# Attention and mixture kernel on eight cores: late loads spread over later steps, query stacks issued by ScalarE

### What does this kernel compute?

```python
q = (layernorm(x) @ Wq + bq).reshape(B, N, 16, 16)     # x: 16 x 100 x 256
k = (y @ Wk + bk).reshape(B, M, 16, 16)                # y: 16 x 361 x 192
v = (y @ Wv + bv).reshape(B, M, 16, 16)
attn = softmax(einsum('bnhd,bmhd->bhnm', q, k) / 4)
out  = einsum('bhnm,bmhd->bnhd', attn, v).reshape(B, N, 256)
x = x + tanh(g) * (relu(out @ W1 + b1) @ W2 + b2)
# then a product-key expert layer (its batch norm needs all 16 batches), a second
# cross-attention, and the sum over 16 experts of x @ w1[e] @ w2[e]
```

### Which lines change?

The query stacks of batch b + 1 are issued by ScalarE in step b, three transfers at each of four places in its list. The context of the first three steps goes ahead of the key stacks. Four late loads move to later steps, one of them in pieces. On TensorE the transposes of x go ahead of the output transposes `nat`, and the query projection ahead of the transposes of `o`.

```diff
@@ sync engine, step b
-                        load_key_stacks(b + 1)
-                        next_context(b + 3)
-                        load_query_stacks(b + 1)
+                        if b <= 3:
+                            next_context(b + 3)
+                        load_key_stacks(b + 1)
+                        if b > 3:
+                            next_context(b + 3)
@@
-                    if b == 1:
+                    if b == 3:
                         sp.dma_start(xs[:, 8:B, :], x[8:B]...)            # 800 KB
-                    if b == 2:
+                    if b == 4:
                         load_context_weights(wlate, wstage_loaded[1], Wk1)
-                    if b == 3:
-                        bo1b, keys, gam, bet (nine small transfers)
+                    if b == 6:
+                        bo1b                                               # own semaphore
+                    if 7 <= b < 11:
+                        one quarter of keys
+                    if 11 <= b < 13:
+                        one half of gam and of bet
@@ GpSimd: gbo is made in step 9 instead of step 6
@@ ScalarE
+                def load_query_stacks(b, q):
+                    act.wait_ge(q_lo, b + 1)
+                    for a, part in enumerate((qhi, qlo, qhi)):
+                        act.dma_start(qstack[32 * a:32 * a + 32, b % 2, :, q, :, :].bitcast(F32),
+                                      part[32 * q:32 * q + 32, b % 2, :, :, :].bitcast(F32)).then_inc(stack_loaded[b % 2], 16)
@@ step b of ScalarE, for b < B - 1
                         drain_xT(b + 2)
+                        load_query_stacks(b + 1, 0)
                     ... drain of oT
                         drain_values(b + 2, 0)
                         round_queries(b + 2)
+                        load_query_stacks(b + 1, 1)
                     ... drain of hT
+                        load_query_stacks(b + 1, 2)
                         round_keys(b + 2, 0)
                         exponentials(b, 0)
                         drain_values(b + 2, 1)
+                        load_query_stacks(b + 1, 3)
                         exponentials(b, 1)
@@ step b of TensorE
+                    if project:
+                        transpose_x(b + 2)
                     if finish:
                         (nat: transposes of oTp)
-                    if project:
-                        transpose_x(b + 2)
                     ...
                         scores(b + 1, 1)
+                    if project:
+                        queries(b + 2)
                     if finish:
                         (oT: transposes of o)
-                    if project:
-                        queries(b + 2)
```

More of the change, by code:

```diff
@@ L122, in program @@
         first_loaded = sem("first_loaded"); loaded = sem("loaded"); x_loaded = sem("x_loaded"); ctx_loaded = sem("ctx_loaded"); e_loaded = [sem(f"e_loaded{i}") for i in range(2)]
-        late_loaded = sem("late_loaded"); pair_loaded = sem("pair_loaded"); own_loaded = sem("own_loaded"); mlp_loaded = sem("mlp_loaded"); rest_loaded = sem("rest_loaded")
+        late_loaded = sem("late_loaded"); bo1_loaded = sem("bo1_loaded"); pair_loaded = sem("pair_loaded"); own_loaded = sem("own_loaded"); mlp_loaded = sem("mlp_loaded"); rest_loaded = sem("rest_loaded")
         zeroed = sem("zeroed"); selected = sem("selected"); gates_ready = sem("gates_ready"); consts_ready = sem("consts_ready")
@@ L338, in _ @@
                             sp.wait_ge(st_full[h], stb(2, b - 1) + 1)
+                        if b <= 3:
+                            next_context(b + 3)
                         load_key_stacks(b + 1)
-                        next_context(b + 3)
-                        load_query_stacks(b + 1)
+                        if b > 3:
+                            next_context(b + 3)
                     if b in HOSTS and HOSTS.index(b) + 2 < B:
                         load_experts(HOSTS.index(b) + 2)
-                    if b == 1:
+                    if b == 3:
                         sp.dma_start(xs[:, 8:B, :], x[8:B].rearrange("b s d -> s b d")).then_inc(last_loaded, 16)
-                    if b == 2:
+                    if b == 4:
                         load_context_weights(wlate, wstage_loaded[1], Wk1)
-                    if b == 3:
[L349 to L354, removed]
+                    if b == 6:
+                        sp.dma_start(bo1b[:], bo1.partition_broadcast(S)).then_inc(bo1_loaded, 16)
+                    if 7 <= b < 11:
+                        i = b - 7
+                        sp.dma_start(keys[32 * i:32 * i + 32, :], (key0, key1)[i % 2]).then_inc(late_loaded, 16)
+                    if 11 <= b < 13:
+                        i = b - 11
+                        sp.dma_start(gam[64 * i:64 * i + 64, :], gamma.rearrange("(p a) -> p a", a=1)).then_inc(late_loaded, 16)
+                        sp.dma_start(bet[64 * i:64 * i + 64, :], beta.rearrange("(p a) -> p a", a=1)).then_inc(late_loaded, 16)
                     if b == LATER_AT[0]:
@@ L361, in _ @@
                 load_experts(LATE[-1])
-                sp.wait_ge(late_loaded, 9 * 16)
+                sp.wait_ge(late_loaded, 8 * 16)
             @block.gpsimd
@@ L460, in _ @@
                         mask_queries(b + 2)
-                    if b == 6:
-                        pool.wait_ge(late_loaded, 9 * 16)
+                    if b == 9:
+                        pool.wait_ge(bo1_loaded, 16)
                         nc.gpsimd.tensor_scalar(gbo[:], bo1b[:], tgate[0:S, 1:2], None, ALU.mult).then_inc(consts_ready, 1)
@@ L590, in _ @@
                         drain_xT(b + 2)
+                    if b < B - 1:
+                        load_query_stacks(b + 1, 0)
                     if b == B:
```

### Where does the old version spend its time?

How to read it: one execution, slowest core, us unless ns; L and a number is a source line. 1 busy time by engine, 2 the same in 40 slices (tenths; PEclk the granted TensorE clock), 3 DMA queues, 4 the chain that set the end, 5 groups by cost and what they waited for, 6 DMA issues and landing times. The chain is left out here.

```text
span 481.9 us, 10807 instructions; the slowest of 8 cores (469.2 to 481.9 us)
## 1 busy us (share of the span) xinstructions
PE 439.1 (91%) x4237; PEld 378.7 (79%) x4237; DVE 316.8 (66%) x667; ACT 211.7 (44%) x463; POOL 123.5 (26%) x206
## 2 busy tenths in 40 slices
PE   7779999949999989999999899999987998987896
PEld 7668877838888878889888788887876878975675
DVE  3598567555787778877878788777513245996332
ACT  4435263513563736637356464562541231304440
POOL 5334034102132342323423232130101012610000
PEclk9988999966999989999999999999989997999999
DMA  7257675994356474565657745647402050000000
GB/s 175 78 116 217 142 220 148 174 247 116 103 139 175 121 219 114 135 189 146 183 181 166 193 115 126 173 110 208 144 1 88 1 196 2 0 2 0 1 1 17
DMA packets 47778, 58.83 MB, mean 122 GB/s; under 512 B 8864, under 2 KB 42352, under 8 KB 47728
## 3 DMA queue, kind: packets, MB, share of 16 engines
q1 hardware_dynamic: 46896, 57.51, 45.1%
q10 hardware_dynamic: 832, 0.63, 0.6%
HBM read 30.28 MB, written 0.20 MB: 63 GB/s over the span
## 5 line engine op out<-in xcount | busy, mean ns | idle before, releaser
L693 DVE TENSOR_REDUCE mx<-psum 100x4 f32<-100x1444 f32 (+1 forms) x72 | 106.5, 1488 | 24.0 <-PE psum L900 24.0
L539 ACT ACTIVATE prob<-psum 120x800 f32<-120x800 f32 (+1 forms) x96 | 75.3, 844 | 27.1 <-PE psum L921 27.1
L921 PE MATMUL psum<-qstack,kstack 128*122 128x200 f32 x384 | 56.7, 284 | 2.6 <-ACT prob L539 1.6
L966 PE MATMUL psum<-e 128*128 128x256 f32 x224 | 54.8, 389 | 0.0
L921 PEld LDWEIGHTS psum<-qstack,kstack 128*122 128x122 f32 x384 | 48.6, 186 | 7.0 <-ACT prob L539 5.4
L852 PE MATMUL psum<-wctx,cparts 128*122 128x256 f32 (+1 forms) x255 | 46.8, 317 | 2.3 <-POOL cparts L237 1.1
L966 PEld LDWEIGHTS psum<-e 128*128 128x128 f32 x224 | 41.1, 193 | 6.6 <-issue 1.9
L852 PE MATMUL psum<-cparts,wctx 128*128 128x362 f32 x180 | 39.2, 351 | 1.7 <-DVE klo L667 1.7
L852 PEld LDWEIGHTS psum<-wctx,cparts 128*122 128x122 f32 x255 | 37.1, 196 | 4.1 <-POOL cparts L237 1.4
L242 DVE SCALAR_TENSOR_TENSOR cparts<-cparts,negupper,ctx 128x362 fp32r<-128x362 f32 x16 | 19.9, 1246 | 26.9 <-ACT cparts L232 26.9
L939 PE MATMUL psum<-prob,v 120*32 120x100 f32 (+1 forms) x1536 | 36.5, 250 | 0.0
(11 more groups left out here) (230 smaller groups left out, 757.9 us busy)
## 6 DMA issues: line engine op xcount, KB each, us to landing
kstack<-khi SPq DMA_DIRECT2D x128, 90.5 KB, 3.2
e<-in_w1T SPq DMA_DIRECT2D x16, 512.0 KB, 4.3
e<-in_w SPq DMA_DIRECT2D x16, 512.0 KB, 5.5
qstack<-qhi SPq DMA_DIRECT2D x128, 50.0 KB, 2.0
kstack<-klo SPq DMA_DIRECT2D x64, 90.5 KB, 3.0
ctx<-in_ctxT SPq DMA_DIRECT2D x15, 361.0 KB, 4.5
qstack<-qlo SPq DMA_DIRECT2D x64, 50.0 KB, 2.3
xs<-in_x SPq DMA_DIRECT2D x1, 800.0 KB
```

The source lines that it names most:

```text
L539: nc.scalar.activation(prob[0:MSIZE[mc], mc, 8 * h:8 * h + 8, :].rearrange("p (g j) s -> p g (j s)", g=2), psum[0:MSIZE[mc], 2 * h:2 * h + ...
L693: nc.vector.reduce_max(mx[:, 8 * c + 2 * q + a:8 * c + 2 * (q + heads):2], psum[0:S, q:q + heads, 0:M], AX.X).then_inc(quad_free, 1)
L921: last = nc.tensor.matmul(bank(2 * h + q // 2, 4 * S, parts=MWIDE)[:, 2 * S * (q % 2):2 * S * (q % 2) + 2 * S], kstack[:, b % 2, h, q, chu ...
L966: last = nc.tensor.matmul(bank(bk, D), e1[:, e % 2, k, 128 * mo:128 * mo + 128], e2[:, e % 2, k, :], start=k == 0, stop=k == 3)
```

### How long did it take before?

| what | value |
|---|---|
| median of three runs | 484.73 us (483.35 to 524.63) |
| profiled execution, its own time | 483.61 us |
| span of its slowest core (of all cores) | 481.9 us (469.2 to 481.9) |
| TensorE (PE) busy | 439.1 us, 91% |
| VectorE (DVE) busy | 316.8 us, 66% |
| ScalarE (ACT) busy | 211.7 us, 44% |
| GpSimd (POOL) busy | 123.5 us, 26% |
| ScalarE busy from 180 to 240 us | 32.97 us of 60 |
| TensorE busy, granted clock, 90 to 120 us | 23.60 us of 30, 0.72 |
| TensorE busy, granted clock, 180 to 240 us | 58.77 us of 60, 1.00 |
| context transfer, 361 KB | median 4.5 us from issue to landing |
| query stack transfers, 50 KB each, x192 | 2.0 and 2.3 us from issue to landing, 0.60 us to issue |

### What happened to the run time?

The kernel now needs 4.3% more time.

| | before | after |
|---|---|---|
| median | 485.11 us (483.35 to 524.63, 4 runs) | 509.21 us (503.37 to 513.48, 4 runs) |
| ratio after / before | | 1.043, 95% interval 1.032 to 1.053 |
| profiled execution: span of the slowest core | 481.9 us | 501.6 us |
| PE, DVE, ACT busy | 439.1, 316.8, 211.7 us | 442.3, 316.6, 212.3 us |
| busy from 180 to 240 us: PE, ACT | 58.77, 32.97 us | 54.35, 30.82 us |

The account below looks back on a forecast made before the run. The prediction took TensorE to bound the steps and summed 484.7 - 11 (late context) - 4 (queries ahead of o) + 9 (ScalarE's issues) = 478.7 us. It predicted 478.5 us, 466 to 492 in 8 cases of 10.

Parts of the forecast that it names:

- TensorE bounds the steps: In a steady stretch of the kernel before, TensorE is busy 58.77 of 60 us and sets the time.
- a late context lengthens one of them: One early step lasted 32.65 us, the next 20.32; issuing its context earlier returns the excess less contention: -11 us.
- projecting the queries ahead of the transposes of o: On TensorE, the queries moved ahead of o fill a wait of 4.1 us over 13 steps: -4 us.
- a DMA issue takes 0.62 us: Each query stack transfer issued by ScalarE takes 0.62 us; twelve a step are 7.4 us.
- twelve a step fit into ScalarE's list: ScalarE holds most issues in idle time; 0.7 us a step reaches TensorE, +9 us over 13 steps.
- The second group: Three issues early in ScalarE's step, where it was said to have idle time to hold them; no cost charged.
- The fourth group: 1.9 us of issues before the second pair of exponentials, slack about 0.5: delay 1.2 us, 0.7 reaching TensorE.
- The case named for the other side: No issuing hidden: every group delays its drain or exponential, TensorE loses about 2.3 us a step, kernel about 500 us.

### Why was the prediction wrong?

It forecast 478.5 us, a gain of 1.2%; the kernel became slower by 4.3%. The main cause is ScalarE's issuing of the query stacks: with it alone the kernel took 508.3 us against 485.7, and with everything but it 476.9 us. With issues of 128 bytes in its place, the real transfers left to the sync engine, it took 503.6 us, against 505.2 for the change itself.

- **That TensorE bounds the steps, and that a late context lengthens one of them, 11 us to be had back: right for the step, not for its cause alone.** The step took 32.65 us before, and after the change none exceeds 23.69. But the 11 us were no gain of the reordering alone: ScalarE's issuing by itself, with the loads in their old places, also ended that wait. Without the issuing the reordering gave back less: with the stacks on the sync engine again, a context two steps later waited behind the moved load of x, and that step took 27.23 us.
- **That projecting the queries ahead of the transposes of o (the attention output) fills a wait of 4 us: failed.** The wait went from o to the score maxima (3.2 to 0.5 us and 1.4 to 5.2 us from 120 to 340 us), and a steady step stayed at 20.34 us against 20.32. By these waits TensorE came to the next scores earlier and stood there for VectorE's maxima instead.
- **That a DMA issue takes 0.62 us and twelve a step fit into ScalarE's list for 9 us in all: this step failed, and it decided the outcome.** The issue time was right, 0.60 us. What went wrong is what reaches TensorE: forecast 0.7 us a step, measured 2.07 in 13 steps. The prediction put three of the four groups of three issues into idle time and charged only the fourth. The runs: the first group is free (471.7 us with it alone on ScalarE), the second costs 13 us (484.6 with the first two), the fourth 19 us (490.4 with the first and fourth), and the third, never run by itself, adds nothing that can be told from the noise.
- **The second group** stands between the rounding of the queries (qhi) and the drain of hT, the MLP's hidden layer. It was counted as free because ScalarE has idle time in that part of the step. But that idle time ends when a product of TensorE is done, 1.4 us after the rounding began, and three issues take 1.9 us or more, in one step of the changed kernel 2.6 us (217.99 to 220.57). A step of the kernel before:

```profile
214.97 0.54 ACT L525 ACTIVATE qhi<-qm 128x400 fp32r<-128x400 f32 x1 [0.50 <-POOL qm L434]
...
216.40 1.05 ACT L612 ACTIVATE hT<-psum,b1s 128x100 f32<-128x100 f32 x4 [0.89 <-PE psum L1072]
```

- **The fourth group**, ahead of the second pair of exponentials, was given a slack of 0.5 us, read from the first half of that pair. The second half has less: TensorE started the eight matmuls on the freed banks 0.96 us late and lost 0.35 us more within them. The group's delay of 1.3 us (the pair began 1.71 us after the pair before it without issues on ScalarE, 3.06 with the first and fourth group) came back almost whole in the step, 20.34 to 21.65 us. Hidden beside the running activation was about 0.5 us of the group's 1.86, a little less than forecast.
- **The case named for the other side, nothing hidden, 2.3 us a step, 30 us in all and about 500 us,** is near the one that came (2.07 a step, 27 us, 505.2), for its reason in two of the four groups. A further 5 us lie outside the 13 steps that the forecast counted.

The cost is that of the sequencer, not of data: the issues of 128 bytes took 0.61 us each. The Trainium skill, in "DMA: Bandwidth & Descriptors", section "Issuing engines are not separate DMA queues", says that starting DMAs on several engines saves only the time on the sequencer, "which is usually small relative to the DMA itself". The first half agrees with this case: with the first group alone on ScalarE a steady step stayed at 20.34 us, and what was gained is that the sync engine, with three issues fewer, sent a late context sooner (4.6 us ahead of the spread of the maxima instead of 0.1; that step took 22.33 us instead of 27.23). Here the sequencer's time was not small: 0.60 us to issue against 2.0 to 2.9 us to land, and hardly anyone waited for a landing (from 60 to 360 us one wait of 2.8 us for a query stack, in both kernels).

Left open: the kernel with the issuing alone has two steps of 25.8 us; the granted clock averaged 0.93 in the one and 0.80 in the other, against 1.00 in the step behind the first, and what lowered it was not followed. The costs of the groups were measured by adding the second and the fourth to the first, in one order only.

### What carries over to other kernels?

A DMA issued from ScalarE was an instruction of 0.6 us in its list, for 50 KB as for 128 bytes; it may stand only where the engine's next instruction is released later than the issues end, and the room is the time to that release, not the engine's idle share (ScalarE was 45% idle and still lost 2 us a step). Where a step is balanced between engines, take the slack from every half of a double-buffered pair, and expect a wait filled on one engine to reappear at the next one unless the loop that sets the step gets shorter. When a late load is moved, look at which other load it now stands in front of.

### What was not expected of the hardware?

- The issue time did not follow the size: 0.60 us for 50 KB and 0.61 us for 128 bytes, on 32 partitions each, median of 168, and 0.37 to 0.46 us for the 800 KB load of x on the sync engine. Single issues took up to 2.0 us. One of 1.33 us (218.61 in the changed kernel) ran beside an issue of the sync engine that took 1.30 us, where the issue of a context takes 0.52 in the median; whether the two hold each other up was not tested.
- The first issue of a group starts beside the activation ahead of it (225.30 us, the drain of v at 225.60), but the next activation starts only when the last issue has ended (227.16 and 227.20).
- With the stacks back on the sync engine, a wait of 3.1 us for a context cost a step 6.9 us, as 7.46 us had cost 12.3 before: in the two stretches of 10 us that hold the wait and what follows it, the granted clock was 0.79 and 0.70 on average, so part of each ran at the lower of its two levels (1.2 of 2.4 GHz). Before it fell TensorE had been busy 9.95 of 10 us at 1.00, and then 7.66 of 10. With the first group on ScalarE a wait of 2.4 us cost its step only 2.0: TensorE was busy 9.95 of 10 us and then 7.98 of 10, and the clock stayed at 1.00 throughout. So a short wait cost about its own length or over twice that, depending on whether the clock fell with it.
